# Reordering ScalarE, VectorE, GpSimd and TensorE around turned copies and low parts in a two-layer perceiver kernel

## The chip, the cores and the metric

One core of one Trainium2 chip runs the whole program. The metric is the device time of one execution in microseconds; the kernel before is given as the median of three runs. The engines are named TensorE (PE in the profile; PEld is its weight load), VectorE (DVE), ScalarE (ACT), GpSimd (POOL) and SyncE (SP), which issues most DMAs.

## The reference, cut to what matters

Two layers on `x` of shape (2, 128, 256), each a cross block, a self block and a feed-forward block, all in float32. The change touches three of the six blocks:

```python
# layer 0, feed-forward: 8 experts, the best one per token, and a shared one
logits = x @ router_w
expert_idx, score = argmax(logits), sigmoid(max(logits))
for e in range(8):
    h = silu(xe @ gate_w[e]) * (xe @ up_w[e])       # xe: the tokens of e, times score
    out = out + where(expert_idx == e, h @ down_w[e], 0)
out = out + silu(x @ shared_gate_w) * (x @ shared_up_w) @ shared_down_w

# layer 1, windowed attention: 16 heads of 128, 4 key heads, causal
q, k = rope(x @ q_kernel), rope(x @ k_kernel)
scores = where(mask, q @ k.T / sqrt(128), -1e30)
out = softmax(scores) @ v @ out_kernel

# layer 1, feed-forward: 32 experts of width 176, six per token, and a shared one
combine = top 6 of the scores, within the 4 best of 8 groups
out = sum_e combine[:, e] * (silu(x @ gate_w[e]) * (x @ up_w[e])) @ down_w[e] + shared
```

Each block's input is the layer norm of `x`, and its output is added to `x`.

## The kernel before

The program is written by hand, one instruction list for each engine; engines wait for each other with semaphores (`pe.wait_ge(h0_ready, 3)`), and every engine works its list in order. So what stands ahead of what on an engine is what the source says, and a wait holds all that is behind it on that engine.

**Products in three parts.** A float32 product that has to be exact and fast is made of three (`product3`, L2059): the operand is split into a high part (a copy rounded to the type `fp32r`, made by ScalarE, tiles ending in `H`) and a low part (operand minus high part, made by GpSimd or VectorE, tiles ending in `L`). TensorE adds high times high, high times low and low times high. So each weight tile is first converted by ScalarE, then subtracted by GpSimd (`w0L`, `guL`, `guSL`, `dnL`) or VectorE (`d0L`), and only then used.

**The expert stage of layer 0** (about 409 to 459 us) has 18 units, `UNITS0`, a pair of expert and batch each. For unit u TensorE turns the activations `h0` (`turn0`, two transposes), runs the gate and up products of unit u + 2 (`gate_up0`), then the down product of unit u (`down0`). ScalarE copies the turned activations out of PSUM (`turned0`, L846, tile `hT0H`), VectorE subtracts for their low part (`turned0`, L1345, tile `hT0L`), and `down0` waits for that. ScalarE also runs the SiLU of unit u + 2 (`silu0`), converts the gate and up weights of one expert (`gates_high`, for u = 1 to 6) and the down weights of one expert (`down_high0`, for u = 2, 4, 6, 7, 8, 9), in this order: copy, SiLU, gate weights, down weights. GpSimd makes `w0L` of the former (`expert_low`, L564), VectorE `d0L` of the latter (`down_low0`, L1333), behind the products of unit u + 2.

**The windowed attention of layer 1** (about 455 to 518 us) has 8 units, a batch and a key head with its four query heads. Projections (`project5`) go through a rotation: VectorE multiplies with cosine and sine into `rc` and `rs` (`rotate`, L1438), and GpSimd adds them for the first six rotations (`rope_add`), VectorE for the last four (L1453); `rope_ready` counts the ten of them. TensorE turns the rotated tile (`turn5`), ScalarE copies it out, TensorE makes the scores; VectorE adds the mask and takes the minimum (`scored5`, L1540), ScalarE takes the exponentials and their sums (L939), VectorE takes the reciprocal of the sums and multiplies (`normalised5`, L1532), TensorE turns the probabilities (`turn_probs`, L2199) and multiplies with the values and the output weights. VectorE also normalises the tokens of the second batch there (`last_tokens(1)`), which TensorE turns and VectorE copies (`copy_batch(9, 1)`) before the keys of that batch can be projected.

**In the same stretch** the weights of the last block are prepared: ScalarE converts the first two gate and up tiles and the shared one (`guSH`, L963), GpSimd subtracts (`gate_up_low` at L615 and L616, `guSL` at L618). Behind these GpSimd has the inverse deviation of the routed tokens (`norm(14, ...)`) and the down low parts.

**The last block** (about 512 to 631 us) runs 16 steps of two experts, 4 to a turn of the loop, with the steps of the last turn written out. In a step (`step6`, L2181) TensorE runs the gate and up products of the next step for the first batch, turns the activations `h6` of this step for both batches (`turn6`), runs the gate and up products for the second batch, then the down products of both batches (`down6`). ScalarE and VectorE make `hTH` and `hTL` of the turned activations, and `down6` waits for `hTL`. The last step has no next one: it is two turns, then two down products. `add_to_x(9)` adds the sums to `x`, and SyncE stores it.

Of the kernel before, what the change touches and what calls it, by code (L numbers as in the profile page):

```python
# [8 lines left out]
ACT = mybir.ActivationFunctionType  # L9
# [3 lines left out]
B = 2  # L13
# [3 lines left out]
GH = NH // NKV  # L17
# [8 lines left out]
E1, M1 = 32, 176  # L26
CH = 2
CW = CH * M1
# [85 lines left out]
def perceiver(nc, a, out):  # L114
# [19 lines left out]
    def sem(name):  # L134
        return ctx.enter_context(nc.semaphore(name))
# [12 lines left out]
    with ctx:  # L148
# [179 lines left out]
        in_bq = [sem(f"in_bq{c}") for c in range(NKV)]  # L328
        in_wkv = sem("in_wkv")
        in_ctx = [[sem(f"in_ctx{b}{c}") for c in range(NC)] for b in range(B)]  # L330
        consts_set = sem("consts_set")
        var_ready, rstd_ready = sem("var_ready"), sem("rstd_ready")
        xn_ready, xT_done, xT_ready = sem("xn_ready"), sem("xT_done"), sem("xT_ready")
# [129 lines left out]
        def _(pool):  # L463
# [151 lines left out]
            gate_up_low(0, 1, gu1[0], 2 * CW)  # L615
            gate_up_low(1, 0, gu1[1], 2 * CW)  # L616
            pool.wait_ge(guH_ready, 3)
            nc.gpsimd.tensor_tensor(guSL[:], gush[:], guSH[:].bitcast(F32), ALU.subtract).then_inc(guL_ready, 1)  # L618
            norm(14, 26, 1)
            down_low(0, 0, dnsh[:], SHW // P)  # L620
# [13 lines left out]
        def _(act):  # L634
# [211 lines left out]
            def turned0(u):  # L846
                act.wait_ge(t0_done, u + 1)
                nc.scalar.activation(hT0H[:].rearrange("p k t -> p (k t)"), ps[5][:, 0:KD * P],
                                     ACT.Copy).then_inc(hT0_ready, 1)
# [8 lines left out]
            def down_high0(e):  # L858
                if e >= NS0:
                    act.wait_ge(down0_done, unit_at(e - NS0, 1) + 1)  # L860
                nc.scalar.activation(d0H[e % NS0][:], d0[:, e], ACT.Copy).then_inc(d0H_ready, 1)
# [4 lines left out]
            silu0(2)  # L866
            for u in range(1, NU0):
                turned0(u)
                if u == 1:
                    router_tanh(1)  # L870
                if u + 2 < NU0:
                    silu0(u + 2)
                if u == NU0 - 2:
                    nc.scalar.activation(warm[:], ones[:, 0:1], ACT.Exp)
                if u in GATES0:
                    gates_high(GATES0[u])
                if u in DOWNS0:
                    down_high0(DOWNS0[u])


            def turned5(r, dst):
# [42 lines left out]
            for s in range(1, B * NKV + 3):  # L924
# [11 lines left out]
                if 0 <= u < B * NKV:  # L936
                    act.wait_ge(soft5, u + 1)
                    for h in range(GH):
                        last = nc.scalar.activation(P5[:, u % 2, h, :], P5[:, u % 2, h, :], ACT.Exp,  # L939
                                                    bias=nmax5[:, u * GH + h:u * GH + h + 1], scale=-1.0,  # L940
                                                    accum_out=sum5[:, 0, u * GH + h:u * GH + h + 1])
                    last.then_inc(exp5, 1)
                if s == 4:
                    values5(1)
                    turned5(rope_at("k", 1), KT5[:, 1])
# [56 lines left out]
        def _(dve):  # L1002
# [201 lines left out]
            def copy_batch(n, b):  # L1204
                dve.wait_ge(xT_done, n)
                nc.vector.tensor_copy(xnT[:, :, b * P:(b + 1) * P],
                                      ps[2][:, 0:KD * P].rearrange("p (k t) -> p k t", k=KD)).then_inc(xT_ready, 1)
# [225 lines left out]
            def last_tokens(b):  # L1433
                dve.wait_ge(rstd_ready, 10 + 3 * b)
                nc.vector.tensor_scalar(xn[:, b, :], x[:, b, :], mv[:, b, 0:1], rstd[:, 24 + b:25 + b],
                                        ALU.subtract, ALU.mult).then_inc(xn_ready, 1)
# [100 lines left out]
                                        sum5[:, 1, u * GH:(u + 1) * GH].unsqueeze(2).broadcast_to([P, GH, P]),  # L1537
                                        ALU.mult).then_inc(norm5, 1)

            def scored5(u):  # L1540

                dve.wait_ge(s5_done, u + 1)
                if u >= 2:
                    dve.wait_ge(pT5_done, u - 1)
                then(nc.vector.scalar_tensor_tensor(
                    out=P5[:, u % 2], in0=ps[4][:].rearrange("p (h k) -> p h k", h=GH), scalar=-SCALE,
                    in1=causal.unsqueeze(1).broadcast_to([P, GH, P]), op0=ALU.mult, op1=ALU.subtract))
                nc.vector.tensor_reduce(nmax5[:, u * GH:(u + 1) * GH], P5[:, u % 2], AX.X, ALU.min).then_inc(soft5, 1)

            residual(1)  # L1550
            linear_branch(1)
            rotated("q", 1)
            linear_sum(1)
            scored5(0)
            last_tokens(1)
            rotated("q", 2)
            copy_batch(9, 1)
            normalised5(0)
            scored5(1)
            rotated("q", 3)  # L1560
            rotated("k", 1)
# [77 lines left out]
        def _(pe):  # L1639
# [538 lines left out]
                elif b == B - 1:  # L2178
                    last.then_inc(d6_done, 1)

            def step6(step, par, blocks, more=True):  # L2181

                if more:
                    gate_up6(step + 1, 0, 1 - par, CW)
                pe.wait_ge(h6_ready, B * (step + 1))
                for b in range(B):
                    turn6(b, blocks)
                if more:
                    gate_up6(step + 1, 1, 1 - par, CW)
                for b in range(B):  # L2190
                    down6(step, b, par, len(blocks), more=more)

            def logits1(b):

# [92 lines left out]
            with pe.Fori(0, E1 // IT - 1) as i:  # L2287
                for c in range(NCH):
                    step6(NCH * i + c + 1, (c + 1) % 2, range(*BLOCKS[c]))
            for c in range(NCH):  # L2290
                step6(E1 // CH - NCH + c + 1, (c + 1) % 2, range(*BLOCKS[c]), more=c < NCH - 1)


# [81 lines left out]
```

## Time and profile before

| | |
|---|---|
| median of 3 runs | 635.18 us (634.45 to 635.3) |
| the profiled execution | 635.36 us, its span 633.6 us |
| TensorE busy | 613.3 us, 97% of the span |
| VectorE busy | 465.9 us, 74% |
| GpSimd busy | 391.2 us, 62% |
| ScalarE busy | 327.2 us, 52% |
| mean granted TensorE clock | 0.997 |

The span is the time from the first to the last instruction of the profiled execution; its own time has 1.76 us more around it. Busy times of TensorE are modelled from its records, so its rows overlap a little, and an idle time in brackets is counted from the modelled end of the instruction before. In a timeline each row has a start, a duration, the engine, the line, the operation and the tiles; `x3` means that consecutive instructions of a kind are merged, and a bracket says how long the engine stood before, and what released it.

### The profile page before, as it was taken

The page shows a single profiled execution, that of the slowest core. Times are in us where ns is not written, and L with a number is a line of the kernel's source. Part 1 is how long each engine was busy: PE and PEld are TensorE (multiplying, and loading weights), DVE is VectorE, ACT ScalarE, POOL GpSimd, SP SyncE. Part 2 cuts the span into 40 slices and gives each one's busy share as a digit, 9 for nine tenths or more (in the row PEclk, how much of TensorE's full clock was granted, in tenths as well). Part 3 has the DMA queues.
Part 4 walks back from the last instruction along what each step waited for, and adds up shares of the span by engine and source line. Part 5 has one row for each costly group of instructions (what it writes and reads, how often), then busy time and mean ns, then how long its engine had stood idle before and what let it go on. Part 6 is the DMA issues. An engine that isn't in the chain of part 4 may idle for free.

```text
span 633.6 us, 9334 instructions
## 1 busy us (share of the span) xinstructions
PE 613.3 (97%) x3112; PEld 462.9 (73%) x3112; DVE 465.9 (74%) x878; ACT 327.2 (52%) x753; POOL 391.2 (62%) x276
## 2 busy tenths in 40 slices
PE   8998998999999999999999999999999999999997
PEld 6666556768667586676866468878756679999997
DVE  5699887989889888899888955665796775433333
ACT  3665834908539075380660533465345754565652
POOL 2867798788768767687675810554142424877772
PEclk9999998999999999999999999999999999999999
DMA  8800000000000006000330007040092101545400
GB/s 304 326 1 1 0 2 1 2 0 28 7 1 2 1 2 266 0 1 1 134 149 2 2 0 315 17 184 1 1 388 94 46 25 58 195 155 180 164 3 17
DMA packets 12521, 48.62 MB, mean 77 GB/s; under 512 B 1856, under 2 KB 2240, under 8 KB 11200
## 3 DMA queue, kind: packets, MB, share of 16 engines
q1 hardware_dynamic: 12192, 47.58, 20.2%
q10 hardware_dynamic: 288, 0.53, 0.3%
q8 instruction: 22, 0.36, 0.2%
q14 instruction: 19, 0.16, 0.1%
HBM read 47.84 MB, written 0.26 MB: 76 GB/s over the span
## 4 chain that ended last, share of the span: by engine, by line
PE 72%; DVE 11%; POOL 8%; ACT 4%; issue 4%; DMA 0%; DVEq 0%; POOLq 0%; ACTq 0%
PE ps L1785 11%; PE ps L2062 7%; PE ps L2064 7%; PE ps L2063 7%; POOL psums L511 6%; PE ps L1774 3%; PE ps L1773 3%; PE ps L1772 3%; PE ps L2255 2%; PE ps L1689 2%; PE ps L2055 2%; PE ps L1963 2%; PE ps L1755 2%; PE ps L1730 2%; PE ps L1729 2%
## 5 line engine op out<-in xcount | busy, mean ns | idle before, releaser
L511 POOL TENSOR_TENSOR psums<-psums,S 128x512 f32<-128x512 f32 x108 | 142.8, 1322 | 14.6 <-POOL psums L511 0.4
L1785 PE MATMUL ps<-S,V 128*128 128x512 f32 x256 | 129.0, 592 | 0.3 <-ACT S L714 0.3
L1084 DVE SCALAR_TENSOR_TENSOR S<-ps,krstd,maskT 128x512 f32<-128x512 f32 x128 | 95.5, 747 | 25.3 <-PE ps L1774 22.0
L1772 PE MATMUL ps<-QH,KH 128*128 128x512 f32 x128 | 91.9, 718 | 1.0 <-DVE S L1084 1.0
L1110 DVE TENSOR_TENSOR S<-S,ps 128x512 f32<-128x512 f32 x128 | 79.1, 678 | 8.9 <-PE ps L1798 8.9
L714 ACT ACTIVATE S<-S 128x512 f32<-128x512 f32 x128 | 73.1, 635 | 7.0 <-DVE S L1110 7.0
L602 POOL TENSOR_TENSOR guL<-gu,guH 128x1408 fp32r<-128x1408 f32 x16 | 51.5, 3216 | 39.6 <-ACT guH L886 39.6
L1074 DVE TENSOR_TENSOR ps<-ps,S 128x512 f32<-128x512 f32 x104 | 71.6, 688 | 0.0
L1591 DVE SCALAR_TENSOR_TENSOR h<-ps,comb,sg 128x176 f32<-128x176 f32 x64 | 22.7, 396 | 60.1 <-ACT sg L902 60.0
L495 POOL TENSOR_TENSOR KL<-K,KH 128x512 fp32r<-128x512 f32 x32 | 42.1, 1317 | 28.9 <-ACT K L651 21.4
L1785 PEld LDWEIGHTS ps<-S,V 128*128 128x128 f32 x256 | 46.4, 189 | 14.6 <-issue 5.0
L685 ACT ACTIVATE QH<-QF 128x512 fp32r<-128x512 f32 x8 | 5.0, 631 | 97.0 <-PE ps L1774 97.0
L1773 PE MATMUL ps<-QL,KH 128*128 128x512 f32 x128 | 50.5, 395 | 0.0
L1774 PE MATMUL ps<-QH,KL 128*128 128x512 f32 x128 | 50.5, 395 | 0.0
L2062 PE MATMUL ps<-guH,xH 128*128 128x352 f32 x128 | 42.8, 334 | 0.0
L1772 PEld LDWEIGHTS ps<-QH,KH 128*128 128x128 f32 x128 | 24.2, 189 | 25.3 <-issue 22.8
L473 POOL TENSOR_TENSOR rstd<-var,halfneg 128x1 f32<-128x1 f32 (+1 forms) x15 | 9.7, 647 | 53.2 <-DVE var L1412 18.2
L1773 PEld LDWEIGHTS ps<-QL,KH 128*128 128x128 f32 x128 | 24.3, 190 | 23.3 <-issue 23.2
L2064 PE MATMUL ps<-guH,xL 128*128 128x352 f32 x128 | 41.3, 322 | 0.0
L2063 PE MATMUL ps<-guL,xH 128*128 128x352 f32 x128 | 41.2, 322 | 0.0
L473 POOL TENSOR_TENSOR krstd<-kvar,halfneg 128x8 f32<-128x8 f32 x16 | 26.3, 1643 | 18.0 <-DVE kvar L1067 17.3
L902 ACT ACTIVATE sg<-ps 128x352 f32<-128x352 f32 (+1 forms) x34 | 15.8, 466 | 40.1 <-PE ps L2064 40.1
(277 smaller groups left out, 1625.2 us busy)
## 6 DMA issues: line engine op xcount, KB each, us to landing
gu<-in_gu SPq DMA_DIRECT2D x16, 704.0 KB, 4.6
dn<-in_down SPq DMA_DIRECT2D x12, 384.0 KB, 3.1
ctxF<-in_ctxT SPq DMA_DIRECT2D x8, 512.0 KB, 11.5
wo<-in_wo SPq DMA_DIRECT2D x2, 2048.0 KB, 9.7
w<-in_w SPq DMA_DIRECT2D x1, 2560.0 KB, 8.5
d<-in_d SPq DMA_DIRECT2D x1, 2304.0 KB, 15.0
wq<-in_wq SPq DMA_DIRECT2D x4, 512.0 KB, 12.3
wsw<-in_wsw SPq DMA_DIRECT2D x1, 2048.0 KB, 7.2
```

The costliest lines, as they stand in the source:

```text
L511: nc.gpsimd.tensor_tensor(psums[n % 2][:], S[:, 0, :] if j == 1 else psums[n % 2][:], S[:, j, :], ALU.add).then_inc(psum_step, 1)
L714: nc.scalar.activation(S[:, j, :], S[:, j, :], ACT.Exp).then_inc(exp_done, 1)
L1074: nc.vector.tensor_tensor(M[:] if j == NT - 1 else MB[:], S[:, 0, :] if j == 1 else MB[:], S[:, j, :], ALU.max).then_inc(max_step, 1)
L1084: nc.vector.scalar_tensor_tensor(out=S[:, j, :].rearrange("p (h q) -> p h q", h=GH), in0=SC[j % 3][:].rearrange("p (h q) -> p h q", h=GH), ...
L1110: nc.vector.tensor_tensor(S[:, j, :], S[:, j, :], MB[:], ALU.subtract).then_inc(sub_done, 1)
L1772: mm(SC[j % 3][:], KH[:, keys], QH[:], start=True, stop=False)
L1773: mm(SC[j % 3][:], KH[:, keys], QL[:], start=False, stop=False)
L1774: mm(SC[j % 3][:], KL[:, keys], QH[:], start=False, stop=True).then_inc(s_done, 1)
L1785: last = mm(PO[:], V[n // 2 % 2][:, j, n % 2, :], S[:, j, :], start=(j == 0), stop=(j == NT - 1))
L2062: mm(dst, lH, rH, start=(start and k == 0), stop=False, skip_group_check=True)
L2063: mm(dst, lH, rL, start=False, stop=False, skip_group_check=True)
L2064: last = mm(dst, lL, rH, start=False, stop=(stop and k == len(pairs) - 1), skip_group_check=True)
```

## The change

Four edits, and nothing else: the amount of arithmetic is the same, except that one multiply goes from VectorE to four ScalarE instructions.

1. ScalarE, expert stage: `down_high0` of a unit comes behind the turned copy of the next unit instead of at the end of its own unit.
2. First attention unit: `normalised5(0)` is replaced by a reciprocal on VectorE and four copies with a scale on ScalarE (a new semaphore `rsum5`); `last_tokens(1)` goes between the mask and the minimum of unit 0, and `copy_batch(9, 1)` ahead of the rotation of query group 2.
3. GpSimd: the subtraction for `guSL` waits until all ten rotations are done.
4. Last block: the turns of the last step come into the step before it, one behind each of its down products.

```diff
--- before.py
+++ after.py
@@ -328,6 +328,7 @@
         in_bq = [sem(f"in_bq{c}") for c in range(NKV)]
         in_wkv = sem("in_wkv")
         in_ctx = [[sem(f"in_ctx{b}{c}") for c in range(NC)] for b in range(B)]
+        rsum5 = sem("rsum5")
         consts_set = sem("consts_set")
         var_ready, rstd_ready = sem("var_ready"), sem("rstd_ready")
         xn_ready, xT_done, xT_ready = sem("xn_ready"), sem("xT_done"), sem("xT_ready")
@@ -615,6 +616,7 @@
             gate_up_low(0, 1, gu1[0], 2 * CW)
             gate_up_low(1, 0, gu1[1], 2 * CW)
             pool.wait_ge(guH_ready, 3)
+            pool.wait_ge(rope_ready, len(ROPE5))
             nc.gpsimd.tensor_tensor(guSL[:], gush[:], guSH[:].bitcast(F32), ALU.subtract).then_inc(guL_ready, 1)
             norm(14, 26, 1)
             down_low(0, 0, dnsh[:], SHW // P)
@@ -866,6 +868,8 @@
             silu0(2)
             for u in range(1, NU0):
                 turned0(u)
+                if u - 1 in DOWNS0:
+                    down_high0(DOWNS0[u - 1])
                 if u == 1:
                     router_tanh(1)
                 if u + 2 < NU0:
@@ -874,8 +878,6 @@
                     nc.scalar.activation(warm[:], ones[:, 0:1], ACT.Exp)
                 if u in GATES0:
                     gates_high(GATES0[u])
-                if u in DOWNS0:
-                    down_high0(DOWNS0[u])
 
 
             def turned5(r, dst):
@@ -940,6 +942,11 @@
                                                     bias=nmax5[:, u * GH + h:u * GH + h + 1], scale=-1.0,
                                                     accum_out=sum5[:, 0, u * GH + h:u * GH + h + 1])
                     last.then_inc(exp5, 1)
+                if u == 0:
+                    act.wait_ge(rsum5, 1)
+                    for h in range(GH):
+                        last = nc.scalar.activation(P5[:, 0, h, :], P5[:, 0, h, :], ACT.Copy, scale=sum5[:, 1, h:h + 1])
+                    last.then_inc(norm5, 1)
                 if s == 4:
                     values5(1)
                     turned5(rope_at("k", 1), KT5[:, 1])
@@ -1537,7 +1544,7 @@
                                         sum5[:, 1, u * GH:(u + 1) * GH].unsqueeze(2).broadcast_to([P, GH, P]),
                                         ALU.mult).then_inc(norm5, 1)
 
-            def scored5(u):
+            def scored5(u, between=lambda: None):
 
                 dve.wait_ge(s5_done, u + 1)
                 if u >= 2:
@@ -1545,17 +1552,18 @@
                 then(nc.vector.scalar_tensor_tensor(
                     out=P5[:, u % 2], in0=ps[4][:].rearrange("p (h k) -> p h k", h=GH), scalar=-SCALE,
                     in1=causal.unsqueeze(1).broadcast_to([P, GH, P]), op0=ALU.mult, op1=ALU.subtract))
+                between()
                 nc.vector.tensor_reduce(nmax5[:, u * GH:(u + 1) * GH], P5[:, u % 2], AX.X, ALU.min).then_inc(soft5, 1)
 
             residual(1)
             linear_branch(1)
             rotated("q", 1)
             linear_sum(1)
-            scored5(0)
-            last_tokens(1)
+            scored5(0, lambda: last_tokens(1))
+            copy_batch(9, 1)
             rotated("q", 2)
-            copy_batch(9, 1)
-            normalised5(0)
+            dve.wait_ge(exp5, 1)
+            nc.vector.reciprocal(sum5[:, 1, 0:GH], sum5[:, 0, 0:GH]).then_inc(rsum5, 1)
             scored5(1)
             rotated("q", 3)
             rotated("k", 1)
@@ -2178,17 +2186,19 @@
                 elif b == B - 1:
                     last.then_inc(d6_done, 1)
 
-            def step6(step, par, blocks, more=True):
-
-                if more:
-                    gate_up6(step + 1, 0, 1 - par, CW)
+            def step6(step, par, blocks, next_blocks=()):
+
+
+                gate_up6(step + 1, 0, 1 - par, CW)
                 pe.wait_ge(h6_ready, B * (step + 1))
                 for b in range(B):
                     turn6(b, blocks)
-                if more:
-                    gate_up6(step + 1, 1, 1 - par, CW)
+                gate_up6(step + 1, 1, 1 - par, CW)
                 for b in range(B):
-                    down6(step, b, par, len(blocks), more=more)
+                    down6(step, b, par, len(blocks))
+                    if next_blocks:
+                        pe.wait_ge(h6_ready, B * (step + 1) + b + 1)
+                        turn6(b, next_blocks)
 
             def logits1(b):
 
@@ -2287,8 +2297,10 @@
             with pe.Fori(0, E1 // IT - 1) as i:
                 for c in range(NCH):
                     step6(NCH * i + c + 1, (c + 1) % 2, range(*BLOCKS[c]))
-            for c in range(NCH):
-                step6(E1 // CH - NCH + c + 1, (c + 1) % 2, range(*BLOCKS[c]), more=c < NCH - 1)
+            for c in range(NCH - 1):
+                step6(E1 // CH - NCH + c + 1, (c + 1) % 2, range(*BLOCKS[c]), range(*BLOCKS[NCH - 1]) if c == NCH - 2 else ())
+            for b in range(B):
+                down6(E1 // CH, b, NCH % 2, BLOCKS[NCH - 1][1] - BLOCKS[NCH - 1][0], more=False)
 
 
 # ---- launch: one core; the host only lays the inputs out ----
```

## Rows read from the trace of the kernel before

**Rows 1.** timeline of ScalarE, 421 to 422 us: start, duration, engine, line, operation

```profile
421.11 0.62 ACT L861 ACTIVATE d0H<-d 128x512 fp32r<-128x512 f32 x1
421.63 0.37 ACT L848 ACTIVATE hT0H<-ps 128x256 fp32r<-128x256 f32 x1
```

**Rows 2.** timeline of TensorE, expert stage, two units

```profile
421.81 0.40 PE L2064 MATMUL ps<-w0H,x0L 128*128 128x512 f32 x1
422.52 0.39 PE L2062 MATMUL ps<-d0H,hT0H 128*128 128x256 f32 x1 [0.31 <-DVE hT0L L1348]
...
435.41 0.39 PE L2064 MATMUL ps<-w0H,x0L 128*128 128x512 f32 x1
435.64 0.28 PE L2062 MATMUL ps<-d0H,hT0H 128*128 128x256 f32 x1
```

**Rows 3.** timeline of VectorE, expert stage

```profile
422.04 0.42 DVE L1348 TENSOR_TENSOR hT0L<-ps,hT0H 128x256 fp32r<-128x256 f32 x1 [1.25 <-ACT hT0H L848]
...
423.15 1.07 DVE L1335 TENSOR_TENSOR d0L<-d,d0H 128x512 fp32r<-128x512 f32 x1
...
433.73 1.20 DVE L1335 TENSOR_TENSOR d0L<-d,d0H 128x512 fp32r<-128x512 f32 x1
```

**Rows 4.** timeline of GpSimd, expert stage, in two stretches

```profile
418.91 4.77 POOL L567 TENSOR_TENSOR w0L<-w,w0H 128x1024 fp32r<-128x1024 f32 x2 [6.65 <-ACT w0H L856]
...
426.66 7.73 POOL L567 TENSOR_TENSOR w0L<-w,w0H 128x1024 fp32r<-128x1024 f32 x3 [0.16 <-ACT w0H L856]
```

**Rows 5.** timeline of VectorE, first attention units

```profile
467.89 0.40 DVE L1435 TENSOR_SCALAR xn<-xres,mv,rstd 128x256 f32<-128x256 f32 x1
...
470.01 1.44 DVE L1536 TENSOR_TENSOR P<-P,sum 128x512 f32<-128x512 f32 x1
...
475.41 0.69 DVE L1536 TENSOR_TENSOR P<-P,sum 128x512 f32<-128x512 f32 x1
```

**Rows 6.** timeline of ScalarE, an instruction of 128x128 without accumulation

```profile
407.24 0.28 ACT L807 ACTIVATE ssw<-ps 128x128 f32<-128x128 f32 x1 [0.41 <-PE ps L1963]
```

**Rows 7.** timeline of TensorE, the projection of k1

```profile
469.94 1.98 PE L2055 MATMUL ps<-wkv,xnT 128*128 128x512 f32 x4 [0.24 <-DVE xnT L1206]
```

**Rows 8.** timeline of GpSimd, the windowed attention and the block behind it

```profile
476.18 1.28 POOL L575 TENSOR_TENSOR rope<-rc,rs 128x512 f32<-128x512 f32 x1 [0.80 <-DVE P L1536]
...
498.68 3.45 POOL L618 TENSOR_TENSOR guSL<-gush,guSH 128x1536 fp32r<-128x1536 f32 x1 [3.17 <-ACT guSH L963]
...
513.91 1.83 POOL L608 TENSOR_TENSOR dnL<-dnsh,dnH 128x768 fp32r<-128x768 f32 x1 [7.27 <-ACT dnH L915]
```

**Rows 9.** timeline of VectorE, a free and a held rotation, and one held later

```profile
479.96 0.69 DVE L1453 TENSOR_TENSOR rope<-rc,rs 128x512 f32<-128x512 f32 x1
...
480.78 0.69 DVE L1536 TENSOR_TENSOR P<-P,sum 128x512 f32<-128x512 f32 x1
...
500.73 1.95 DVE L1453 TENSOR_TENSOR rope<-rc,rs 128x512 f32<-128x512 f32 x1
...
513.95 1.81 DVE L1511 TENSOR_TENSOR grp<-pair 128x8 f32<-128x8 f32 x1
```

**Rows 10.** timeline of TensorE, behind the last rotation

```profile
503.55 0.66 PE L2205 MATMUL ps<-consts,P 128*128 128x128 f32 x4 [0.16 <-DVE P L1536]
504.96 1.13 PE L2243 MATMUL ps<-KT,QT 128*128 128x128 f32 x8 [0.76 <-DVE nmax L1548]
```

**Rows 11.** timeline of TensorE, the longest stand

```profile
99.38 0.41 PE L1810 MATMUL ps<-consts,psums 128*128 128x128 f32 x2 [2.16 <-POOL psums L511]
```

**Rows 12.** a stretch: us, busy by engine, granted clock (0.50), DMA, GB/s

```profile
100.20:103.60 3.40, 3.40 (x11) 2.64 (x10) 2.81 (x5) 0.63 (x1) 3.40 (x2) 0.50 0.01 2
```

**Rows 13.** timeline of TensorE, the last two steps

```profile
624.67 0.28 PE L2062 MATMUL ps<-dnH,hTH 128*128 128x256 f32 x1
...
626.83 0.82 PE L2168 MATMUL ps<-consts,h 128*128 128x128 f32 x6
...
628.58 0.35 PE L2062 MATMUL ps<-dnH,hTH 128*128 128x256 f32 x1 [0.94 <-DVE hTL L1601]
```

## The prediction

> **What bounds the kernel now.** I read the page's busy table first: TensorE is busy nearly all the time, so a change pays only where TensorE stands still and something else ends that stand. The waits of TensorE, grouped, say what ends its stands and on which tile. Then the timelines of the three stretches that the diff touches, each engine against TensorE: the expert stage (about 418 to 436 us), the first heads of the windowed attention (466 to 476), its end (498 to 507) and the last two steps (624 to 631). Last the stretches with their granted clock. The profiled execution took 635.36 us, of which 633.6 are the span; the median of the runs is 635.18. All sums below are differences within the profiled execution; I put them on the median, which is 0.18 lower.
>
> **Edit 1, down parts behind the turned copies (L866 to L878).** Before, ScalarE converts the next down weights at 421.11 and copies the turned `hT0H` at 421.63 [rows 1]; TensorE waits for what VectorE makes of that copy. From the last gate matmul at 421.81 to the down product at 422.52 it takes 0.71, where an undisturbed pair shows 0.23 (435.41 to 435.64) [rows 2]: a loss of 0.48, and the first matmul behind a stand takes 0.39 instead of 0.28 [rows 2], so about 0.6. It happens for u = 3, 5 and 7. The copy moves up by 0.52 (421.63 to 421.11), its product would be ready 0.89 later at 422.00, and TensorE is there at 421.81 + 0.23 = 422.04: that stand goes. Taken alone, three such stands are 3 × 0.48 = 1.4.
>
> What is late next is in [rows 3, 4]. On VectorE the subtraction `d0L` (L1335), which reads two tiles of SBUF, starts at 423.15 and ends at 424.22; GpSimd's `w0L` ends at 418.91 + 4.77 = 423.68. At the third one GpSimd ends at 426.66 + 7.73 = 434.39 and `d0L` at 433.73 + 1.20 = 434.93. Both end some 0.54 behind GpSimd, wherever they began: they stand until it is done. Behind `d0L` in VectorE's queue is `hT0L` of the next turn, and TensorE waits for that. Before, TensorE came late enough not to notice. With the stands of u = 3, 5, 7 gone it comes earlier at u = 4, 6, 8, and `d0L` does not, except as far as GpSimd's chain does. Only the last of these counts: GpSimd's six subtractions take 2.4 to 2.6 each and follow one another; the fourth waited 0.16 for ScalarE [rows 4], which now comes earlier, and I allow as much again for the last one's wait, so I put the end of the chain at 434.0 instead of 434.39. Then `d0L` ends at 434.54, `hT0L` starts at 434.5, and TensorE follows 0.48 later (422.52 behind 422.04 [rows 2, 3]) at 434.98, against 435.64 [rows 2]: 0.66 less, minus 0.1 for a first matmul behind a stand. I take **-0.6**, with bounds 0 (`d0L` ends where it did and more) and -1.4. The converts that move land 0.5 to 1 us ahead of the subtraction that reads them; the weights they make are used two units later, so they cost nothing.
>
> **Edit 2, ScalarE scales the first probabilities (L942, L1547 to L1558).** The multiply at 470.01 took 1.44, twice the 0.69 of the free one at 475.41 [rows 5], since it met GpSimd. It leaves VectorE. ScalarE gets four copies of 128x128; a ScalarE instruction on 128x128 takes 0.28 [rows 6], so at most 1.12. But `last_tokens` (0.40 at 467.89 [rows 5]) now stands ahead of the minimum and the copy of the turned tokens ahead of rotation q2. The minimum, and with it the exponentials, comes some 0.36 later, the rotation 0.42 later. TensorE's projection of k1 starts at 469.94 [rows 7], right behind the copy of the tokens; it now starts behind the rotation, which I work out at 470.04: +0.1. The scaled probabilities are there at about 470.27 + 1.12 = 471.4, while that projection runs to 470.04 + 1.98 = 472.0: covered. Were a copy twice as long, 472.5 would be late by 0.5. The next chain (turn, copy, exponentials of unit 1, multiply at 475.41) was held 0.2 by VectorE's order, which is now free: it gives the 0.1 back. **-0.05**, bounds -0.3 and +0.5.
>
> **Edit 3, shared low part behind the last rotation (POOL, L617).** Before, GpSimd's `guSL` runs from 498.68 for 3.45 [rows 8], and the last rotation's add (L1453) at 500.73 stood until then: 1.95 instead of 0.69 [rows 9]. With the new wait it takes 0.69 and ends at 501.42. What is queued behind the wait on GpSimd is `guSL` itself, the `rstd` of the routed tokens and the down low parts, all needed later. But who runs at 501.42? VectorE's next two-tile operation is the multiply L1536; where the add was free, it started at 480.78, and the add ended at 479.96 + 0.69 = 480.65: 0.13 later, the reciprocal between them [rows 9]. GpSimd starts 0.08 after the VectorE instruction that releases it (475.41 + 0.69 = 476.10, start 476.18 [rows 5, 8]). So `guSL` starts at 501.50 and the multiply at 501.54: GpSimd is 0.04 ahead, and holds for 3.45. The trace has that very case: GpSimd's `dnL` starts at 513.91 and runs 1.83, VectorE's L1511 starts 0.04 later, and an operation of 8 elements takes 1.81 [rows 8, 9]. So the multiply stands until 504.95 and ends 0.55 later at 505.50. Before, it ended 0.06 ahead of TensorE's turn at 503.55 [rows 10]; the turn comes at 505.56, **+2.0**. The mask and minimum that follow on VectorE and the scores at 504.96 [rows 10] move with it, and from there on each engine is released by another of this chain; I find no slack. The Trainium skill (SBUF — State Buffer, Who interferes with whom) says that issue order decides which engine blocks, and that the loser blocks for the whole instruction; by that rule the sum is the same +2.0 if GpSimd is first and the gain of the rival below if it is not.
>
> The clock comes on top. TensorE stood 0.16 ahead of this turn and 0.76 ahead of the scores [rows 10]; now it stands some 2.2 and then 0.8. After the start the trace has one fall of the granted clock, to 0.50 (1.2 of 2.4 GHz) at 100.2 us for 3.4 us, and what TensorE did before it was to stand 2.16 [rows 11, 12]; the stand of 0.94 in [rows 13] brought none. At 0.50 half of the busy time is lost, 1.7 at most; part of the slow stretch would lie in the waits, at least 0.9 is left. I take **+1.4** if it falls, 0 if not.
>
> **Edit 4, last turns one step sooner (L2181, L2290).** Before, both down products (624.67 to 626.83, 1.08 each), then both turns, then 0.94 of standing until 628.58; a turn's path through ScalarE and VectorE is 1.75 [rows 13]. After: turn 0 at 625.75, its product ready at 627.50; the second down product in between, some 0.35 for the turn, so turn 1 at 627.18 and its product ready at 628.93. The first last product runs from 627.53 and hides in it. The second one started at 628.58 + 1.15 = 629.73 and now starts at 628.95 or a little later: **-0.7**, bounds -0.5 and -0.9. `h6` is ready before each turn, and the sum into `x` and the output follow as before.
>
> **The sum.** -0.6 - 0.05 + 2.0 + 1.4 - 0.7 = +2.05: 635.18 + 2.05 = 637.2.
>
> **The rivals.** (a) The same stand, but the clock holds: 2.05 - 1.4 = +0.65, 635.8. For it: the turns in the middle of the stand, and that one fall is little evidence. (b) Faster: VectorE's multiply gets ahead of `guSL`. It decides at 0.04 us, the lead of GpSimd. Then the add's saving of 1.95 - 0.69 = 1.26 [rows 9] comes through, nearly all of it, since TensorE's two stands behind it are 0.4 and 1.0 by starts; I take -1.2, and -0.6 - 0.05 - 1.2 - 0.7 = -2.55: 632.6. Against it are the even spacing of the releases and the case of 513.95. (c) ScalarE's copies are long or edit 1 only moves its stands: +0.5 each on the forecast, up to 638. That the change doesn't do what it says is (b) and (c) in part: edit 1 moves a stand from odd to even units.
>
> **How the numbers follow.** Forecast 0.55 (its own range 636.4 to 637.8, from 0.9 to 1.7 for the clock and the bounds of the rest), (a) 0.23, (b) 0.15, (c) and others 0.07. The range 635.0 to 638.0 holds the forecast, (a) and most of (c); it leaves (b) out. 0.2% is 1.27 us, about what a measurement of this kernel can tell from no change. Faster: (b) and a little, 0.17. Within: (a) and the low end of the forecast, 0.28. Slower: 0.55.
>
> **What would show it.** L1453's last instance at 0.69 and one L1536 near 4 us, with `guSL` beginning between them; TensorE's turn released by that multiply after some 2.2; a second stretch at clock 0.50 shortly after. In the expert stage no stand at u = 3, 5, 7 and small ones at u = 4, 6, 8. At the end no stand of 0.94 ahead of the last products but one of some 0.3 in the middle. The forecast is wrong if the multiply at the last rotation takes 0.69.

## The result and the profile after

The changed kernel takes **632.41 us** in the median of seven runs (632.14 to 633.44), against 634.45 (634.01 to 635.55) for the kernel before in seven runs. The ratio is **0.9963, 95% interval 0.9954 to 0.9973**: 2.0 us faster. The forecast was 637.2, 2.0 slower, with a range from 635.0; the measured time lies below the range, 0.2 from the 632.6 of rival (b). The profiled execution took 632.21, its span 630.4, the granted clock is 1.000 throughout.

The busy table of the changed kernel's page (busy us, share of the span, instructions):

```profile
span 630.4 us, 9339 instructions
PE 612.9 (97%) x3112; PEld 463.0 (73%) x3112; DVE 462.9 (73%) x877; ACT 328.3 (52%) x757; POOL 391.1 (62%) x276
```

TensorE's busy time is nearly the same (613.3 before). VectorE has 3.0 less, 2.7 of it because a multiply of 1.44 left it and a rotation of 1.95 became 0.69. So the gain is in how TensorE waits (each stretch of waiting is called a stand here), and it is read stretch by stretch. Each stretch runs from the start of one of TensorE's instructions to the start of a later one, the last of them to the end of its last matmul, in the profiled execution of each kernel (us):

```
stretch (from, to)                     before  after
A  turn of unit 3 -> turn of unit 9     15.92  15.36   edit 1
B  -> scores of the 7th attention unit  62.79  62.79   edit 2
C  -> turn of the 7th probabilities      9.59   8.72   edit 3
D  -> TensorE's last matmul            122.24 121.47   edit 4
sum                                    210.54 208.34
```

The differences are -0.56, 0.00, -0.87 and -0.77, in sum -2.20. Ahead of stretch A another 0.95 lies between these two profiles, which is the clock and not the change (last part of this section).

**Edit 1.** Timelines of the changed kernel in the expert stage (start, duration, engine, line, operation, tiles; in brackets the stand ahead and what ended it), TensorE, VectorE and GpSimd, against [rows 2 to 4]:

```profile
420.85 0.39 PE L2072 MATMUL ps<-w0H,x0L 128*128 128x512 f32 x1
421.08 0.35 PE L2070 MATMUL ps<-d0H,hT0H 128*128 128x256 f32 x1
...
428.19 0.40 PE L2072 MATMUL ps<-w0H,x0L 128*128 128x512 f32 x1
428.86 0.39 PE L2070 MATMUL ps<-d0H,hT0H 128*128 128x256 f32 x1 [0.27 <-DVE hT0L L1355]
```

```profile
422.19 1.11 DVE L1342 TENSOR_TENSOR d0L<-d,d0H 128x512 fp32r<-128x512 f32 x1
...
427.22 1.25 DVE L1342 TENSOR_TENSOR d0L<-d,d0H 128x512 fp32r<-128x512 f32 x1
...
432.39 1.24 DVE L1342 TENSOR_TENSOR d0L<-d,d0H 128x512 fp32r<-128x512 f32 x1
```

```profile
417.96 15.13 POOL L568 TENSOR_TENSOR w0L<-w,w0H 128x1024 fp32r<-128x1024 f32 x6 [6.66 <-ACT w0H L858]
```

From the last gate matmul to the down product it is 0.23 at unit 3 (420.85 to 421.08), where it was 0.71. At unit 6 it is 0.67 (428.19 to 428.86): the stand has moved to the even units, behind a `d0L` that takes 1.25. GpSimd's six subtractions now follow each other without a gap.

**Edit 2.** TensorE and ScalarE of the changed kernel at the first probabilities, against [rows 5, 7]:

```profile
468.62 1.95 PE L2063 MATMUL ps<-wkv,xnT 128*128 128x512 f32 x4 [0.51 <-DVE rs L1453]
470.41 0.60 PE L2215 MATMUL ps<-consts,P 128*128 128x128 f32 x4
```

```profile
468.76 1.28 ACT L948 ACTIVATE P<-P,sum 128x128 f32<-128x128 f32 x4 [0.24 <-DVE sum L1566]
```

The four copies take 1.28 and end at 470.04, while the projection runs to 470.57; TensorE turns the result when it is through. The stand ahead of that projection has grown from 0.24 to 0.51.

**Edit 3.** The place on which the forecast hung, GpSimd, VectorE and TensorE at the last rotation, against [rows 8 to 10]:

```profile
500.05 3.98 POOL L620 TENSOR_TENSOR guSL<-gush,guSH 128x1536 fp32r<-128x1536 f32 x1 [6.05 <-DVE rope L1460]
```

```profile
499.22 0.69 DVE L1460 TENSOR_TENSOR rope<-rc,rs 128x512 f32<-128x512 f32 x1
...
500.03 0.69 DVE L1543 TENSOR_TENSOR P<-P,sum 128x512 f32<-128x512 f32 x1
```

```profile
501.65 0.60 PE L2215 MATMUL ps<-consts,P 128*128 128x128 f32 x4
502.55 1.16 PE L2253 MATMUL ps<-KT,QT 128*128 128x128 f32 x8 [0.30 <-ACT QT L885]
```

The rotation takes 0.69, and so does the multiply: it starts at 500.03 and `guSL` at 500.05. VectorE is 0.02 ahead, and it is GpSimd that is held (3.98 instead of 3.45). TensorE's turn stands no more, and the scores behind it wait 0.30 for ScalarE's copy of the queries, where they waited 0.76 for VectorE.

**Edit 4.** The last two steps on TensorE, against [rows 13]:

```profile
624.76 0.49 PE L2176 MATMUL ps<-consts,h 128*128 128x128 f32 x3
625.11 0.36 PE L2070 MATMUL ps<-dnH,hTH 128*128 128x256 f32 x1
...
626.14 0.28 PE L2072 MATMUL ps<-dnH,hTL 128*128 128x256 f32 x1
626.52 0.36 PE L2070 MATMUL ps<-dnH,hTH 128*128 128x256 f32 x1
```

The turn is followed at once by the last products. The stand of 0.94 is gone; between the two last products 0.38 pass instead of 0.12.

**The clock.** TensorE's longest stand in the changed kernel, and the stretch behind it with its granted clock (column after the busy times), against [rows 11, 12]:

```profile
99.46 0.41 PE L1818 MATMUL ps<-consts,psums 128*128 128x128 f32 x2 [2.19 <-POOL psums L512]
```

```profile
100.20:103.60 3.40, 3.27 (x17) 2.25 (x15) 2.86 (x6) 2.04 (x4) 3.40 (x2) 1.00 0.01 2
```

The stand is as long as before (2.16), and the clock stayed at 1.00 behind it, where it had fallen to 0.50. The code there is the same in both kernels. Five of the seven runs of the changed kernel have a mean clock of 1.000 (median 632.32) and two 0.997 (633.23), the mean that the profiled run of the kernel before has with its one fall. Of 22 runs of the kernel before, taken beside the second set of experiments, 13 have 1.000 (634.25) and 9 have 0.997 (635.43). So one fall costs some 0.9 to 1.2 us and comes or doesn't come, and the kernels differ by about 2 us in either group.

### The profile page after: what moved, and what is told of

It is laid out like the page before. It is cut to its first block, busy times and chain, and to the rows that moved or that the text cites. A ratio compares the mean times of both kernels' runs of the same rounds, so it can differ in the third digit from the quotient of the medians.

```text
span 630.4 us, 9339 instructions
## 1 busy us (share of the span) xinstructions
PE 612.9 (97%) x3112; PEld 463.0 (73%) x3112; DVE 462.9 (73%) x877; ACT 328.3 (52%) x757; POOL 391.1 (62%) x276
## 4 chain that ended last, share of the span: by engine, by line
PE 73%; DVE 10%; POOL 8%; issue 4%; ACT 4%; DMA 1%; SPq 0%; DVEq 0%; POOLq 0%; ACTq 0%
PE ps L1793 11%; PE ps L2070 7%; PE ps L2072 7%; PE ps L2071 7%; POOL psums L512 6%; PE ps L1781 3%; PE ps L1782 3%; PE ps L1780 3%; PE ps L2265 2%; PE ps L2063 2%; PE ps L1697 2%; PE ps L1971 2%; PE ps L1763 2%; PE ps L1738 2%; PE ps L1737 2%
```

## The experiments

Theory: what starts first at the last rotation decides, and it was decided by the order of GpSimd's two waits. Main rival: the late start belongs to the subtraction itself, or the gain comes from another edit. All ratios below are to the kernel before in runs on the same chip; stretches are A to D as above.

### The two waits swapped

```diff
-            pool.wait_ge(guH_ready, 3)
             pool.wait_ge(rope_ready, len(ROPE5))
+            pool.wait_ge(guH_ready, 3)
             nc.gpsimd.tensor_tensor(guSL[:], gush[:], guSH[:].bitcast(F32), ALU.subtract)
```

> The changed kernel with the two waits ahead of GpSimd's guSL in the other order, so that the one that is fulfilled late (the last rotation) is the one that the subtraction itself carries. In the changed kernel the separate wait instruction came 0.035 behind the release and guSL 0.109 behind that, 0.144 in all, and VectorE's multiply began 0.022 ahead of guSL. Theory one (which of the two starts first decides, and the separate wait instruction is what cost GpSimd its lead): guSL starts about 0.08 behind the release as other GpSimd instructions with one late wait do, 0.04 ahead of the multiply; the multiply then takes 3.4 to 4 instead of 0.69, TensorE's turn comes 2.9 later, and the kernel is 2.9 us slower than the changed one (about 0.5 to 1 slower than before), or 3.7 to 4.3 if the clock falls behind that stand. Theory two (the 0.144 belongs to this form of subtraction, not to the order of the waits): multiply 0.69 and the time of the changed kernel, within 0.2. Theory three (GpSimd first, but the multiply is hardly held): guSL ahead by 0.04 and a multiply below 1.5, at most 0.8 slower than the changed kernel.

Measured: ratio **1.0047 (1.0034 to 1.0060)**, median 637.73. Nothing but the order of two waits turns a kernel that is 0.37% faster than before into one that is 0.47% slower. GpSimd, VectorE, TensorE (with the start and the end of stretch C), and the granted clock behind:

```profile
500.00 3.43 POOL L620 TENSOR_TENSOR guSL<-gush,guSH 128x1536 fp32r<-128x1536 f32 x1 [5.99 <-DVE rope L1460]
```

```profile
499.23 0.69 DVE L1460 TENSOR_TENSOR rope<-rc,rs 128x512 f32<-128x512 f32 x1
...
500.04 3.93 DVE L1543 TENSOR_TENSOR P<-P,sum 128x512 f32<-128x512 f32 x1
```

```profile
497.64 1.16 PE L2253 MATMUL ps<-KT,QT 128*128 128x128 f32 x8
...
504.03 0.66 PE L2215 MATMUL ps<-consts,P 128*128 128x128 f32 x4 [2.21 <-DVE P L1543]
505.44 2.05 PE L2253 MATMUL ps<-KT,QT 128*128 128x128 f32 x8 [0.76 <-DVE nmax L1556]
...
510.59 0.60 PE L2215 MATMUL ps<-consts,P 128*128 128x128 f32 x4
```

```profile
505.40:508.80 3.40, 3.36 (x13) 3.16 (x14) 2.74 (x8) 1.58 (x8) 0.55 (x1) 0.58 0.00 0
```

TensorE of the kernel before, start and end of stretch C:

```profile
499.14 1.16 PE L2243 MATMUL ps<-KT,QT 128*128 128x128 f32 x8
...
508.73 0.60 PE L2205 MATMUL ps<-consts,P 128*128 128x128 f32 x4
```

`guSL` starts 0.04 ahead, the multiply takes 3.93, TensorE stands 2.21, and the clock falls: this is the forecast's picture, row by row. Stretch C is 12.95, 3.36 more than before (forecast 2.0 + 1.4). Up to the turn it is 504.03 - 497.64 = 6.39 against 503.55 - 499.14 = 4.41, or +1.98; the rest, 1.38, comes where the clock is down. Theory one holds, and its upper case for the clock. In the profiled run the clock held at 99 us, and its time of 636.43 is 4.2 above the changed kernel's profiled run, which is the whole difference in stretch C (12.95 - 8.72 = 4.23). The other four runs have a mean of 0.995, which fits a fall at both places, and lie some 1.5 higher; so part of the ratio of 1.0047 is the fall at 99 us and not the order of the waits.

Start times to three digits, from these traces, of GpSimd instructions with two waits (release = end of the instruction that fulfils the late wait):

```
kernel                        late wait is   release   GpSimd starts        VectorE's multiply
changed                       second         499.909   500.053  (+0.144)    500.031 (+0.122)
new wait alone                second         500.499   500.643  (+0.144)    500.620 (+0.121)
gates sooner, first form      second         416.954   417.096  (+0.142)
waits swapped                 first          499.919   499.998  (+0.079)    500.040 (+0.121)
waits swapped, two halves     first          500.974   501.053  (+0.079)    501.096 (+0.122)
behind the multiply           first          501.475   501.553  (+0.078)
gates sooner, second form     first          418.377   418.455  (+0.078)
```

Four starts at 0.08 and three at 0.14, split by which of the two waits in the source is the late one. The three other kernels below that keep the changed kernel's waits (without edit 2, without edit 4, without the low part of the down weights) repeat 0.144, and `guSL` in the two kernels with the gate converts sooner repeats 0.079. VectorE's multiply comes 0.12 behind the release each time, between the two.

### Behind the multiply

```diff
+            pool.wait_ge(norm5, 6)
             pool.wait_ge(guH_ready, 3)
-            pool.wait_ge(rope_ready, len(ROPE5))
```

> The changed kernel with guSL behind the multiply of the seventh unit instead of behind the last rotation, so that VectorE is ahead whatever the start. Theory (the multiply already got ahead in the changed kernel): multiply 0.69, guSL begins some 0.7 later, and the time of the changed kernel within 0.2; what guSL would hold then is the mask's operation behind the multiply, which reads PSUM, and the next two-tile operations, which come later. Rival (guSL later holds the small operations behind it, or its late end makes the routed rstd late): 0.3 to 1.5 slower than the changed kernel.

Measured: ratio 0.9967 (0.9954 to 0.9979), stretch C 8.73 against 8.72. GpSimd and VectorE:

```profile
501.55 3.45 POOL L620 TENSOR_TENSOR guSL<-gush,guSH 128x1536 fp32r<-128x1536 f32 x1 [6.80 <-DVE P L1543]
```

```profile
500.78 0.69 DVE L1543 TENSOR_TENSOR P<-P,sum 128x512 f32<-128x512 f32 x1
```

The same time as the changed kernel, with an order that no longer rests on 0.02 us. (The multiply is that of the sixth unit, as the count of 6 in the wait says; the expectation calls it the seventh.)

### The new wait taken out, and alone

The changed kernel without edit 3, and the kernel before with edit 3 only. The edit of the second:

```diff
             pool.wait_ge(guH_ready, 3)
+            pool.wait_ge(rope_ready, len(ROPE5))
```

> The changed kernel without the wait ahead of guSL (edit 3 undone, the other three kept). Theory from the comparison of the two traces (edit 3 gave 0.9): guSL starts early, the last rotation's add takes about 1.95 again, and the kernel takes 0.9 more than the changed one. If the gain in that stretch came instead from the order of VectorE's queue that edit 2 changed: the same as the changed kernel within 0.2.

> The kernel before with edit 3 alone (the wait ahead of guSL). Theory from the traces: the last rotation's add at 0.69, the multiply 0.02 ahead of guSL, and 0.9 less than before. Since the order rests on 0.02 to 0.04 us, the other outcome is that GpSimd is first here: a multiply of some 4 and 2.0 more than before, as the forecast had it, or 2.8 to 3.4 more if the clock falls.

Measured without it: ratio 0.9985 (0.9976 to 0.9993), stretch C 9.58. Alone: 0.9980 (0.9970 to 0.9989), stretch C 8.72. GpSimd and VectorE, first without it, then alone:

```profile
496.69 3.45 POOL L619 TENSOR_TENSOR guSL<-gush,guSH 128x1536 fp32r<-128x1536 f32 x1 [3.16 <-ACT guSH L969]
```

```profile
498.75 1.94 DVE L1459 TENSOR_TENSOR rope<-rc,rs 128x512 f32<-128x512 f32 x1
```

```profile
500.64 3.99 POOL L619 TENSOR_TENSOR guSL<-gush,guSH 128x1536 fp32r<-128x1536 f32 x1 [6.05 <-DVE rope L1454]
```

```profile
500.62 0.69 DVE L1537 TENSOR_TENSOR P<-P,sum 128x512 f32<-128x512 f32 x1
```

Edit 3 is worth 0.86 to 0.87 in stretch C, with the other three edits and without them, and with the wait the multiply is 0.02 ahead in both kernels.

### Edit 1 alone, and its limit

The kernel before with edit 1 only; and the changed kernel in which VectorE writes zeros instead of subtracting for the down weights of experts 3 to 5, so that this low part is left out:

```diff
                 dve.wait_ge(d0H_ready, e + 1)
+                if 3 <= e <= 5:
+                    nc.vector.memset(d0L[e % NS0][:].bitcast(F32), 0.0).then_inc(d0L_ready, 1)
+                    return
```

> The kernel before with edit 1 alone (ScalarE's down converts behind the copies of the turned tiles). Theory of the forecast (three stands of about 0.48 at units 3, 5 and 7 go, smaller ones come at units 4, 6 and 8, where VectorE's subtraction of the down weights stands until GpSimd is done): 0.6 less than before by the stage's end, not 1.4. Rival (the stands only move): no difference, within 0.1. Rival (nothing follows): 1.4 less.

> The changed kernel, in which the low part of the down weights of experts 3 to 5 is set to zero instead of being subtracted: that part of the computation is left out, so that VectorE's operation there reads nothing from SBUF. Theory (the small stands of TensorE at units 4, 6 and 8 come from this subtraction standing until GpSimd's subtraction is done): they go, and the stage ends 0.3 to 0.9 earlier than in the changed kernel. Rival (ScalarE's converts of the gate weights are what bounds there): stands stay, under 0.15 of difference.

Measured: edit 1 alone 0.9996 (0.9987 to 1.0005), stretch A 15.36 as in the changed kernel; the ratio doesn't tell 0.6 us from none, the stretch does. Without the subtraction 0.9960 (0.9945 to 0.9975), stretch A 14.41, 0.95 less than the changed kernel. VectorE and TensorE of the latter at the unit that showed 0.67 above:

```profile
427.06 0.48 DVE L1343 MEMSET d0L<- 128x512 f32 x1
```

```profile
427.99 0.40 PE L2075 MATMUL ps<-w0H,x0L 128*128 128x512 f32 x1
428.23 0.38 PE L2073 MATMUL ps<-d0H,hT0H 128*128 128x256 f32 x1
```

The product follows in 0.24. So the three stands are worth 0.56 + 0.95 = 1.51 when nothing comes behind them (the prediction worked out 1.4), and the subtraction for `d0L` takes back all but 0.56. Part of the 0.95 may be that writing zeros takes 0.48, where a free subtraction takes 0.68 (last experiment).

### Without edit 2

> The changed kernel without edit 2 (VectorE multiplies the first probabilities again, and the tokens and the copy stand where they stood before). Theory (the multiply of 1.44 leaves a queue that has slack, and the projection of k1 starts 0.05 to 0.1 later instead): the same as the changed kernel within 0.15, with the 1.44 multiply back in the trace and TensorE's stand ahead of the k1 projection gone. Rival (the multiply was on the path): 0.3 to 0.7 slower than the changed kernel.

Measured: 0.9969 (0.9957 to 0.9981), stretch B 62.77 against 62.79. VectorE and TensorE:

```profile
468.46 1.44 DVE L1537 TENSOR_TENSOR P<-P,sum 128x512 f32<-128x512 f32 x1
```

```profile
468.40 1.98 PE L2057 MATMUL ps<-wkv,xnT 128*128 128x512 f32 x4 [0.24 <-DVE xnT L1207]
```

The held multiply of 1.44 and the shorter stand are back, and the time is the same: edit 2 gains nothing that these runs can show.

### Without edit 4

> The changed kernel without edit 4 (the last two turns behind both down products again). Theory: the stand of 0.94 ahead of the last products comes back, and the kernel takes 0.7 to 0.8 more than the changed one. Rival (the end of the program hides it, since the last output's transfer sets the end): under 0.2 more.

Measured: 0.9980 (0.9971 to 0.9989), stretch D 122.22 against 121.47, 0.75 more. TensorE:

```profile
627.79 0.36 PE L2070 MATMUL ps<-dnH,hTH 128*128 128x256 f32 x1 [0.94 <-DVE hTL L1609]
```

### GpSimd first, in two halves

```diff
+            pool.wait_ge(rope_ready, len(ROPE5))
             pool.wait_ge(guH_ready, 3)
-            pool.wait_ge(rope_ready, len(ROPE5))
-            nc.gpsimd.tensor_tensor(guSL[:], gush[:], guSH[:].bitcast(F32), ALU.subtract).then_inc(guL_ready, 1)
+            for k in range(KD):
+                part = nc.gpsimd.tensor_tensor(guSL[:, k], gush[:, k], guSH[:, k].bitcast(F32), ALU.subtract)
+            part.then_inc(guL_ready, 1)
```

> The changed kernel with the waits in the other order (GpSimd first by 0.04) and guSL in two instructions of half its size. Theory (VectorE's multiply stands for the GpSimd instruction that runs and gets its turn behind it): the first half runs 1.73, the multiply ends about 0.55 behind it, 2.2 to 2.3 instead of 3.93, and TensorE's turn comes some 0.7 later than in the changed kernel instead of 2.4; TensorE's stand is then 0.6 to 0.7 and the clock holds behind it: 0.6 to 0.8 slower than the changed kernel. Rival (the second half follows the first so closely that the multiply stands for both): a multiply of 3.9, 2.9 slower than the changed kernel, 4.2 with the clock's fall.

Measured: 0.9992 (0.9983 to 1.0001). VectorE, TensorE, and the clock:

```profile
501.10 2.31 DVE L1545 TENSOR_TENSOR P<-P,sum 128x512 f32<-128x512 f32 x1
```

```profile
503.46 0.66 PE L2217 MATMUL ps<-consts,P 128*128 128x128 f32 x4 [0.57 <-DVE P L1545]
504.87 1.13 PE L2255 MATMUL ps<-KT,QT 128*128 128x128 f32 x8 [0.76 <-DVE nmax L1558]
```

```profile
503.90:507.20 3.30, 2.54 (x17) 2.20 (x16) 2.60 (x8) 2.25 (x9) 1.73 (x2) 1.00 0.00 0
```

The multiply takes 2.31 as worked out: it stands for the instruction that runs and gets its turn before the next one. TensorE stands 0.57, then 0.76, and the clock stays at 1.00. Stretch C is 9.95. The turn comes 0.74 later than in the changed kernel, as expected; the scores behind it then wait 0.76 again, so the whole is 1.23 and not 0.6 to 0.8: that expectation missed.

### Gate converts sooner

A try at the 0.95 that `d0L` still costs, on top of the kernel with `guSL` behind the multiply:

```diff
-GATES0 = {1: 3, 2: 4, 3: 5, 4: 6, 5: 7, 6: 8}
+GATES0 = {1: 4, 2: 5, 3: 6, 4: 7, 5: 8}
...
                 if u == 1:
+                    gates_high(3)
                     router_tanh(1)
...
+            pool.wait_ge(sel0_ready, 1)
             for e in range(NE0, E0 + 1):
                 expert_low(e)
```

> A version that should be faster than the changed kernel: the changed kernel with guSL behind the multiply of the seventh unit (where its order doesn't rest on 0.02 us), and in the expert stage each gate convert of ScalarE sooner (expert 3 ahead of the router's tanh, the others one unit sooner), with GpSimd's first subtraction of the six released by the router's weights. GpSimd's chain then begins at about 417.48 instead of 417.96 and follows itself without gaps, so that each subtraction ends shortly before VectorE's subtraction of the down weights starts. Theory: VectorE's three subtractions take 0.6 to 0.8 instead of 1.11 to 1.25, the stands at units 4, 6 and 8 shrink to 0 to 0.1 each, and the stage ends 0.5 to 0.9 earlier than in the changed kernel (0.95 is the most, from the run without the subtraction). Rival (ScalarE's converts now make the turned copy of unit 2 late, 0.15, and GpSimd's subtractions meet VectorE at other places): 0.2 less to 0.3 more than the changed kernel.

Measured: 1.0033 (1.0022 to 1.0045), a miss. VectorE and TensorE:

```profile
417.40 2.12 DVE L1335 TENSOR_TENSOR r<-r,r0m 128x8 f32<-128x8 f32 x1
...
419.75 2.07 DVE L1338 TENSOR_TENSOR sel<-r,r0m 128x8 f32<-128x8 f32 x1
```

```profile
422.73 0.58 PE L2072 MATMUL ps<-d0H,hT0H 128*128 128x256 f32 x1 [3.40 <-DVE hT0L L1357]
```

The wait named the router of the first batch, which was through long before; GpSimd ran beside the second batch's router, two operations on 8 elements took 2.1 each, and TensorE stood 3.40. With `sel0_ready, 2` instead:

> The version with the gate converts sooner once more, with GpSimd's first subtraction of the six released by the second batch's router weights (fulfilled at about 417.40 of the changed kernel's time) instead of the first batch's, which had been there long before, so that GpSimd ran beside the router's two operations on 8 elements and held each for 2.1. ScalarE's turned copy of unit 2 kept its time there (417.78), so nothing of the rival is left on that side. Theory: the router's operations take 0.17 again, GpSimd's chain begins at about 417.48 instead of 417.96, its subtractions end at about 422.3, 427.3 and 432.3 where VectorE's start at 422.19, 427.0 and 431.8, these take 0.6 to 1.1, and the stage ends 0.4 to 0.8 earlier than in the changed kernel. Rival (VectorE's subtractions come earlier as TensorE does and are held as long as before): under 0.15 of difference.

Measured: 0.9971 (0.9961 to 0.9981), stretch A 14.97, 0.39 less than the changed kernel. VectorE and GpSimd:

```profile
423.17 0.68 DVE L1344 TENSOR_TENSOR d0L<-d,d0H 128x512 fp32r<-128x512 f32 x1
...
428.01 1.00 DVE L1344 TENSOR_TENSOR d0L<-d,d0H 128x512 fp32r<-128x512 f32 x1
...
432.94 1.26 DVE L1344 TENSOR_TENSOR d0L<-d,d0H 128x512 fp32r<-128x512 f32 x1
```

```profile
418.45 15.20 POOL L568 TENSOR_TENSOR w0L<-w,w0H 128x1024 fp32r<-128x1024 f32 x6 [6.18 <-DVE sel L1338]
```

The first `d0L` is free, the second is held for half as long as before, the third as long as before: VectorE's starts lie 4.84 and 4.93 apart, while GpSimd takes 15.20 for six subtractions, 5.07 for two, and falls behind. The stretch gains 0.39, just under the least that was expected (0.4). The whole time doesn't show it: the interval overlaps that of the changed kernel, and two of the ten runs at full clock took 633.7 and 633.9, for a reason that stays open.

## Why the prediction was wrong

**Edit 1: right.** -0.56 for -0.6, with the stands at units 3, 5, 7 gone and smaller ones at 4, 6, 8 behind `d0L`. The run without the subtraction shows that `d0L` is what comes behind. GpSimd's chain was expected to end at 434.0 on the old scale; it ended at 417.96 + 15.13 = 433.09, and the 0.95 that this profile lies ahead make it 434.04.

**Edit 2: right in size, not in its parts.** 0.00 for -0.05. The copies took 1.28, over the 1.12 that was put as the most, and the projection started 0.19 later, counted from the turn of unit 9 (468.62 - 434.84 against 469.94 - 436.35), where 0.1 was forecast. The projection covered the copies, and by the 7th attention unit nothing is left of either.

**Edit 3: wrong, and this step failed:** "GpSimd starts 0.08 after the VectorE instruction that releases it ... So `guSL` starts at 501.50 and the multiply at 501.54". The multiply came 0.12 behind the release, as worked out. GpSimd came 0.144 behind it. The 0.08 was read from [rows 5, 8], where the late wait is the first one ahead of the instruction. In the diff the late wait is added as the second one, behind `guH_ready`. With the order swapped the very 0.08 comes back, and with it the sign of the forecast. The prediction took the start from one case and didn't ask whether the new instruction had its waits in the same order. The trace of the kernel before holds the other case too: 88 of GpSimd's 108 additions into `psums` (L511), whose second wait is for the addition before, start 0.141 to 0.144 behind its end (the one at 89.994 follows one that ends at 89.850). The sign that the prediction named for being wrong came: the multiply at the last rotation took 0.69.

**The price behind that step was right.** In the swapped kernel the turn comes 1.98 later than before (forecast 2.0) and the clock takes 1.38 (1.4). The Trainium skill (SBUF — State Buffer, Who interferes with whom) says that issue order decides which of the two blocks. The runs agree: with `guSL` 0.04 ahead the multiply takes 3.93 and `guSL` 3.43, and with the multiply 0.02 ahead they take 0.69 and 3.98. What was mis-stated is the chance: a lead of 0.04, read from one case, carried 0.78 for the one side and 0.15 for the other.

**Rival (b) came, at a smaller price.** -0.87 for -1.2. The turn gained 0.39, as worked out; the scores behind it gained 0.51 instead of 0.8, since ScalarE's copy of the queries became the late one, with 0.30.

**Edit 4: right.** -0.77 for -0.7, confirmed by its removal (0.75).

**The base.** The forecast took 635.18 as the time before. The profiled execution contains a fall of the clock at 100 us, and that median lies among the times of runs that show one (635.17 to 635.64 in the 22 runs above); four of the seven runs of before lie between 634.0 and 634.5. With the steps as they came, -2.20, the base of 634.45 gives 632.25, and measured were 632.41. That rival (b)'s 632.6 lies so near is in part luck: its base was 0.73 too high and its gain of 2.55 was 0.35 too large.

## What to carry to other kernels

When two engines are released by the same instruction and one of them would hold the other, work out both starts from instructions with the same number and order of waits, and treat a lead as small as the 0.02 to 0.04 us here as open until that is done, with both outcomes priced. Better, make the order certain: here a wait on the multiply itself cost nothing (stretch C 8.73 against 8.72), and `guSL` can't start ahead of it. Where a stand is taken away, look for the instruction that was late but not latest: `d0L` took back some two thirds of edit 1, and only a run without it shows how much.

## What the runs showed of the hardware that was not expected

- The start of a GpSimd instruction with two waits behind its release is 0.078 to 0.079 if the first in the source is the late one, and 0.141 to 0.144 if the second is. The trace has the second wait as an instruction of its own ahead of the subtraction, while the subtraction carries the first. With the waits swapped that instruction is done at 497.15, long before the release; in the changed kernel it is the late one, at 499.944, 0.035 behind the release, and the subtraction follows 0.109 later.
- A stand of TensorE of 2.16 to 2.20 at the same place and with the same code brought a clock of about 0.50 in some executions and none in others: in the kernel with `guSL` behind the multiply, the stretch that stayed at 1.00 above shows this row.

```profile
100.20:103.60 3.40, 3.40 (x10) 2.70 (x9) 2.82 (x5) 0.71 (x2) 3.40 (x2) 0.52 0.01 2
```

- With the stands of 2.21 and 0.76 of the swapped kernel the profiled run shows a fall, and the mean clock of the other four runs fits one too; with 0.57 and 0.76 there was none. With the stand of 3.40 of the first form with the gate converts sooner there was one, and it began at 422.34, 0.39 before that stand ended:

```profile
422.70:425.70 3.00, 2.98 (x11) 2.78 (x12) 0.79 (x2) 1.50 (x3) 2.29 (x1) 0.50 0.00 0
```

What decides it at 100 us stays open.
